# Four chained attention layers: two changed orders, VectorE's evacuations in the last attention and ScalarE's exponentials in the second

## What was changed

In the last attention (`n == 3`), VectorE's evacuations of part (0, 0), Q and the first K, leave head 0 and stand behind the score of head 1; so they come behind the copy of head 0's transposes. In the second attention (`n == 1`), ScalarE issues the exponential of head `i + 2` instead of `i + 1` at head 0, one more (head 3) behind Q's raw copy, and from head 1 on that of head `i + 3`.

```diff
@@ VectorE, evacuate_part
                 late = n == 0 and k == "K" and m in uses[i, 0]
-                if runs(AUX_WINDOW[k], u) and late == (m not in uses[i, part]):
+                later = n == 3 and i == 0
+                if runs(AUX_WINDOW[k], u) and not later and late == (m not in uses[i, part]):
                     evacuate(u, j, par, m)
@@ VectorE, step
                     sum_squares(j)
+                if n == 3 and i == 1 and runs(W_N, u):
+                    for m in uses[0, 0]:
+                        evacuate(u, j, par, m)
                 evacuate_part(u, j, par, i, 0)
@@ ScalarE, step
+            lead = 2 if n == 1 else 1
             if runs(W_W, u):
-                softmax(u, par, 0)
+                for i in range(lead):
+                    softmax(u, par, i)
             for i in range(UH):
-                if runs(W_W, u) and i + 1 < UH:
-                    softmax(u, par, i + 1)
+                if runs(W_W, u) and i + lead < UH:
+                    softmax(u, par, i + lead)
...
                 evacuate_part(u, j, par, i, 0)
+                if n == 1 and i == 0:
+                    lead = 3
+                    if runs(W_W, u):
+                        softmax(u, par, lead)
                 if runs(W_W, u) and i % 2 == 1:
                     move_odd(u, i)
```

## What the kernel has to compute

```python
# attention 1 (the second): self attention, 16 heads of 64, rotary, 16 memory + 16 persistent keys
q, k = (rope(q), rope(k))
kf = jnp.concatenate([k_extra, pm, k], axis=2)
vf = jnp.concatenate([v_extra, pm, v], axis=2)
scores = jnp.where(mask[None, None], jnp.einsum('bhid,bhjd->bhij', q, kf) * DH ** (-0.5), -1e+30)
o = jnp.einsum('bhij,bhjd->bhid', jax.nn.softmax(scores, axis=-1), vf)

# attention 3 (the last): cross attention, 16 heads of 16
xn, kvn = rmsnorm(x, gq), rmsnorm(kv, gkv)
q = (xn @ wq.T).reshape(B, S, 16, 16)
k = (kvn @ wk.T).reshape(B, K, 16, 16)
v = (kvn @ wv.T).reshape(B, K, 16, 16)
attn = jax.nn.softmax(jnp.einsum('bshd,bkhd->bhsk', q, k) * scale, axis=-1)
o = jnp.einsum('bhsk,bkhd->bshd', attn, v).reshape(B, S, D_MODEL)
return xn + o @ wo.T + bo
```

## The kernel as it stood

| what | value |
|---|---|
| median of 3 runs (lowest, highest) | 5509.88 us (5501.13, 5515.5) |
| the profiled execution's own time | 5502.5 us |
| its span | 5500.7 us |
| busy: TensorE matmul, VectorE, ScalarE | 5047.9 us (92%), 3649.4 us (66%), 3243.0 us (59%) |
| mean granted TensorE clock | 0.967 |
| exponentials (line 800), all shapes: mean of one, and of the accumulator read behind it | 546 ns, 191 ns |
| score with row maximum, 100x361 (line 653): mean of one | 531 ns |

### Profiler output for the unedited kernel

The page is one execution under the profiler, slowest core; times in us unless marked ns, Lnnn a source line. Parts: engine busy times, 40 slices in busy tenths (PEclk is TensorE's granted clock), DMA queues, the critical chain, the costliest instruction groups (busy, mean ns, idle before and its releaser), DMA issues. The chain is left out here.

```text
span 5500.7 us, 130953 instructions
## 1 busy us (share of the span) xinstructions
PE 5047.9 (92%) x38469; PEld 4716.7 (86%) x38469; DVE 3649.4 (66%) x10523; ACT 3243.0 (59%) x9089; POOL 1200.9 (22%) x964
## 2 busy tenths in 40 slices
PE   6999999999998778999997799999997979999999
PEld 5888888888888767888887699999997979898898
DVE  4666766666665655666666478787786655656555
ACT  4666666666665443444443477777774446666665
POOL 2444444444443001222210022222220000000000
PEclk8999999999999888999998899999998999999999
DMA  4344444334443212222212232222221111111111
GB/s 123 108 112 112 114 111 111 110 110 115 111 115 89 88 38 75 66 65 65 68 52 61 55 94 72 74 75 73 75 72 34 40 49 43 41 44 42 41 44 31
DMA packets 350401, 414.68 MB, mean 75 GB/s; under 512 B 111942, under 2 KB 320960, under 8 KB 350272
## 3 DMA queue, kind: packets, MB, share of 16 engines
q1 hardware_dynamic: 348272, 408.78, 27.1%
q10 hardware_dynamic: 2000, 4.26, 0.2%
HBM read 234.19 MB, written 127.56 MB: 66 GB/s over the span
## 5 line engine op out<-in xcount | busy, mean ns | idle before, releaser
L470 PE MATMUL a_ps<-a_values,a_probsT 121*100 121x64 f32 (+2 forms) x10240 | 1181.0, 245 | 92.7 <-DVE a_probsT L674 72.6
L470 PEld LDWEIGHTS a_ps<-a_values,a_probsT 121*100 121x100 f32 (+1 forms) x10240 | 1097.0, 168 | 186.6 <-DVE a_probsT L674 103.9
L800 ACT ACTIVATE a_scores<-a_scores,a_expbias 100x361 f32<-100x361 f32 (+1 forms) x2048 | 1115.3, 546 | 175.9 <-DVE a_expbias L667 93.7
L455 PE MATMUL a_ps<-w_ident,a_scores 100*121 100x100 f32 (+1 forms) x5120 | 858.4, 265 | 7.4 <-ACT a_scores L800 4.6
L455 PEld LDWEIGHTS a_ps<-w_ident,a_scores 100*121 100x121 f32 (+1 forms) x5120 | 776.7, 185 | 37.6 <-ACT a_scores L800 21.7
L653 DVE CUSTOM_DVE_ANT_0 a_scores<-a_ps,a_mask 100x361 f32<-100x361 f32 x1024 | 543.6, 531 | 251.5 <-PE a_ps L439 201.8
L989 POOL TENSOR_TENSOR a_src_lo<-a_src,a_src_hi 128x724 fp32r<-128x724 f32 (+1 forms) x128 | 192.4, 1503 | 2001.5 <-ACT a_src_hi L905 1996.7
L961 POOL TENSOR_TENSOR a_scores<-a_scores,w_cmask 100x722 f32<-100x722 f32 x256 | 411.0, 1605 | 922.5 <-DMA a_scores<-relpos_skew 914.1
L911 ACT COPY a_probsT<-a_ps 121x300 f32<-121x300 f32 (+1 forms) x1024 | 374.8, 366 | 384.1 <-PE a_ps L455 379.9
L674 DVE COPY a_probsT<-a_ps 121x300 f32<-121x300 f32 (+1 forms) x1024 | 422.7, 413 | 192.2 <-PE a_ps L455 191.9
L653 DVE CUSTOM_DVE_ANT_0 a_scores<-a_ps,a_scores 100x361 f32<-100x361 f32 x512 | 272.7, 533 | 226.5 <-PE a_ps L418 213.0
(11 more groups left out here) (249 smaller groups left out, 12303.9 us busy)
## 6 DMA issues: line engine op xcount, KB each, us to landing
relpos_skew<-a_relpos SPq DMA_DIRECT2D x256, 359.4 KB
a_scores<-relpos_skew SPq DMA_DIRECT2D x256, 282.0 KB
a_src<-in_ctxT SPq DMA_DIRECT2D x96, 361.0 KB, 3.2
a_rope_swapped<-a_rope_raw SPq DMA_DIRECT2D x512, 50.0 KB
a_ctx_v<-in_ctxT SPq DMA_DIRECT2D x64, 361.0 KB, 3.0
a_rope_kswapped<-a_rope_kraw SPq DMA_DIRECT2D x256, 50.0 KB
a_rope_kswapped<-a_rope_kraw SPq DMA_DIRECT2D x256, 45.1 KB
attn_out<-a_yout SPq DMA_DIRECT2D x96, 100.0 KB
```

Source lines behind the costliest of these rows:

```text
L455: mm = pe.transpose(ptb[i % 2][0:cn, t * T:(t + 1) * T], S[wpar][:, i, c0:c0 + cn], W["ident"][0:T, 0:T])
L470: mm = pe.matmul(out, PT[i % 2][0:cn, t * T:(t + 1) * T], v, start=(t == 0), stop=(t == last))
L800: act.activation(s, s, ACT.Exp, bias=nb[wpar][:, i:i + 1], scale=1.0, accum_out=sums[wpar][:, i:i + 1]).then_inc(probs.sem, 1)
```

## On the chip

Change in run time: -0.67%.

| | before | after |
|---|---|---|
| median of 4 runs (lowest, highest) | 5508.33 us (5501.13, 5515.5) | 5466.86 us (5462.89, 5475.59) |
| the profiled execution's own time, and span | 5502.5 us, 5500.7 us | 5462.89 us, 5461.1 us |
| busy: TensorE matmul, VectorE, ScalarE | 5047.9, 3649.4, 3243.0 us | 5058.9, 3649.0, 3240.8 us |
| mean granted TensorE clock | 0.967 | 0.962 |
| start of the last V product of the last attention | 5473.3 us | 5433.9 us |

The ratio is 0.9933, with a 95% interval from 0.9916 to 0.9949: the kernel is faster by 0.67%. The two medians are 41 us apart, where 60 were forecast. VectorE and ScalarE do the same work in the same time; TensorE's busy time is 11 us longer with the same 38469 matmuls.

A forecast was written before the change was run, and what follows sets the result against it. TensorE was taken to bound both changed stages, idle only when waiting for a copy or an exponential. From 5510 us, 58 us (last attention) and 2 us (second attention) were taken off, giving 5450 us, range 5425 to 5484.

The forecast's parts named there:

- TensorE's wait for VectorE's copy: Last attention, first weighting: the wait of 1.04 us a unit, 49.8 us over 48 units, goes when the copy comes first.
- 0.4 us of it would come back: Last attention, V product: Q's evacuation ends later, so a wait of some 0.4 us for Q's bank comes back.
- The gain of an undisturbed unit: Last attention: 0.9 to 1.0 us a unit stays gained, about 58 us over the 62 units with both kinds of work.
- the sum itself: Whole kernel: 5510 us less 58 us in the last attention and 2 us in the second gives 5450 us.
- the second attention would give next to nothing: Second attention: the fourth transposes' 0.23 us wait ends but becomes a longer wait soon after; gain 2 us, at most 14.
- The way to a slower kernel that was named: V product's bank wait equals the saving; second attention's raw copies come about 0.5 us late: about 5540 us; chance slower 0.04.

## Review

### Why the forecast was right in its direction and 17 us too far

The last attention runs 64 units, a unit being eight heads of one batch element. A unit's length is the time from one of VectorE's instructions for the negated row maxima (line 667) to the next. An episode is a stretch of 3.4 us in which TensorE's granted clock is 0.50, that is 1.2 instead of 2.4 GHz; a unit without one is called undisturbed. Four orders of VectorE's evacuations of Q and the first K were measured, all with the same instructions. The episodes are those of one profiled execution each, from 4480 to 5440 us; the medians of the second row are from other runs than those of the first (its own runs of the kernel before had a median of 5508.33 us).

| kernel (order in the last attention) | undisturbed pair of units | episodes | granted clock, 4560 to 5360 us | median |
|---|---|---|---|---|
| before: Q and K ahead of the copy | 15.56 + 15.76 us | 8 | 0.98 | 5506.73 us |
| the change: behind the copy and the second score | 14.54 + 14.70 us | 23 | 0.96 | 5466.86 us |
| the same with K ahead of Q | 15.03 + 15.18 us | 9 | 0.98 | 5474.7 us |
| behind the copy, ahead of the second score | 14.25 + 14.43 us | 0 | 1.00 | 5416.42 us |

The main cause of the gain: in the last attention VectorE used to evacuate Q and the first K before it copied the first transposes, and TensorE had to wait for that copy at the first weighting: its matmuls stood idle for 1.04 us in each unit, and the weight load ahead of them for 1.38 us. With the copy first this wait is gone, and 0.34 us of idle time of the weight load comes back at the V product. An undisturbed unit takes 14.54 or 14.70 us instead of 15.56 or 15.76 us, which is 1.04 us less, over 62 units 64 us. Of these, 25 us came back by TensorE's clock: its episodes at half clock rose from 8 (of 1.14 us each, 9 us) to 23 (of 1.49 us each, 34 us). That leaves 39 us, and the last V product of the last attention is 39.4 us earlier, at a start of the stage that is 0.4 us earlier. The medians, 41 us apart, fit this.

Point by point:

- That TensorE's wait for VectorE's copy would go was right. The trace after has no such wait, and with the last attention's order alone changed the kernel took 5469.47 us, as much as with both changes.
- That 0.4 us of it would come back as a wait of the V product for the PSUM bank that it shares with Q was right: it was 0.34 us, it grew to 0.83 us when K was evacuated before Q, and it went when Q was evacuated ahead of the second score.
- The gain of an undisturbed unit, forecast as 0.9 to 1.0 us or 58 us in all, was 1.04 us or 64 us. A small miss to the cautious side: the idle time of the weight load, 1.38 us, less the 0.34 us that came back is 1.04 us. With no wait left, the units are 14.25 and 14.43 us, 0.28 us shorter still.
- The step that failed is the sum itself, 5510 - 58 - 2 = 5450 us. It took every matmul to be as long after as before and had no term for the clock. The runs showed 25 us there, and the 6 us more of gain in the undisturbed units hid a part of them. That the clock takes such amounts is shown by the kernel with K evacuated first: each unit is 0.49 us longer than with the change, 30 us over 62 units, but the kernel was only 8 us slower, as 14 episodes fell away.
- That the second attention would give next to nothing was right: with its order alone changed the ratio to the kernel before was 1.0001 (0.999 to 1.0013), which does not tell the 2 us of the forecast from nothing. The 0.23 us that the fourth transposes waited turned into a wait of the weighting behind them, 0.25 to 0.47 us, since ScalarE's copy stands behind the V copy, two exponentials and the high part of the attention in either order.
- The way to a slower kernel that was named, a bank wait as long as the saving and late raw copies, did not come about. The strongest risk to the sum was another, the clock, and it was not named.

Why there are more episodes is shown as far as this. They do not follow from less idle time, as the kernel with the least has none. All those between 4480 and 5440 us, in every kernel that has them, start 0.5 to 0.9 us behind the negated row maxima (line 667) of a unit, so at the end of the unit's last weightings or just behind them (in the unit with the fall at 4963.34 us these end at 4963.63), and this work is the same in all of these kernels. With the change they repeat: an episode makes the pair of units 14.54 + 16.18 = 30.72 us long, and the next one comes after 30.7 us, so again at the same place of the second unit after it. It goes on so for 18 episodes in a row, and for 20 in the kernel with the last attention's order alone. But the same two kernels also run pairs of 29.24 us without any episode, for 205 us (from 5086 us) in the one and 345 us (from 4485 us) in the other, so the order alone does not settle it. With pairs of 31.3 us they come 17 to 205 us apart, with pairs of 30.2 us 92 us apart, and with pairs of 28.7 us never.

The Trainium skill, "TensorE: Matmul & The Clock Gate", section "What's actually happening", says that the gate passes one of two rates by how busy the array has lately been. The trace agrees on the two rates: the granted clock is 0.50 or 1.00, and the eight matmuls of the Q product take 1.86 us at 0.50 and 1.03 us at 1.00. Its section "HAM oscillation — how this bites in real kernels" tells of a fall that comes back with every tile, through an idle gap that comes back with it. Here the fall comes back too, but ahead of it TensorE was busy for 3.36 of 3.40 us, and for 11.08 of the 11.10 us before those, so the gap is not needed, and the measurement decides.

What makes one end of a unit fall and another not stays open. No run tried other lengths of a unit than these four. That the length decides, together with where the first fall comes to lie, is the reading that is left, and it is not shown.

### What to carry to other kernels

When a wait is taken from an engine whose clock is granted, read the granted clock and the duration of one fixed matmul on both sides, and keep a term for it: here 25 of 64 us went that way, and two orders of the same instructions that differ by 0.28 us a unit, 17 us over 62 units, differed by 50 us in all. When work is moved behind a copy, move it no further than the wait needs: the next user of its buffer (here the V product in Q's bank) waits for it, while the score in between could wait (with the evacuation ahead of that score no such wait was left, and the units were 0.28 us shorter). An instruction issued earlier only moves the wait by one place, where the same consumer soon waits for another instruction of that engine whose time does not move (here 0.23 us at a transpose became 0.22 us more at the weighting behind it).

### What the runs showed of the hardware

- TensorE's granted clock fell to half for 3.4 us in the middle of dense work, with no idle gap ahead, up to 20 times in a row at steps of 30.7 us; each fall cost 1.49 us. In the kernel before it cost 1.14 us (16.9 us against 15.76 us for such a unit), as a part of it took the place of the wait for VectorE's copy: the weight load's wait was 1.01 us in such a unit, where it is 1.38 us in an undisturbed one:

```profile
4985.34 0.60 PEld L470 LDWEIGHTS a_ps<-a_values,a_probsT 121*100 121x100 f32 x6 [1.01 <-DVE a_probsT L674]
```

- Of all kernels, the one with the least idle time of TensorE, 2.2 of 800 us, was the only one whose clock stayed at 1.00 over that stretch (4560 to 5360 us); the others had 0.96 to 0.98.
- The spread between the four runs with the change, 5462.89 to 5475.59 us, goes with the mean granted clock, 0.962 and 0.963 in the two shortest and 0.959 in the longest.
